# Two-layer cross attention: the first max row transfer of each half issued by ScalarE instead of SyncE

**Trace summary.** How to read it: one execution, slowest core, us unless ns; L and a number is a source line. 1 busy time by engine, 2 the same in 40 slices (tenths; PEclk the granted TensorE clock), 3 DMA queues, 4 the chain that set the end, 5 groups by cost and what they waited for, 6 DMA issues and landing times.

```text
span 299.1 us, 7263 instructions; the slowest of 8 cores (294.1 to 299.1 us)
## 1 busy us (share of the span) xinstructions
PE 278.6 (93%) x2842; PEld 244.1 (82%) x2842; DVE 186.5 (62%) x573; ACT 137.9 (46%) x311; POOL 60.5 (20%) x109
## 2 busy tenths in 40 slices
PE   5789899988899999989999999999999998899997
PEld 3588699767799988968999988898987887686875
DVE  4844577654327887865359787654498986217733
ACT  2644334682231276754322586654321267344760
POOL 2608436000039100000264000000390001040000
PEclk9999889699999999999999999999999999999999
DMA  7977684028738312562275311504583002570001
GB/s 213 286 251 159 167 195 130 20 65 201 173 92 206 86 25 50 115 188 66 48 189 126 83 71 39 137 24 97 116 190 72 23 2 61 105 168 4 5 2 41
DMA packets 22052, 32.10 MB, mean 107 GB/s; under 512 B 5596, under 2 KB 17338, under 8 KB 22011
## 3 DMA queue, kind: packets, MB, share of 16 engines
q1 hardware_dynamic: 17442, 22.66, 29.6%
q0 software_dynamic: 3552, 7.83, 11.3%
q10 hardware_dynamic: 1024, 1.15, 1.4%
HBM read 11.93 MB, written 0.57 MB: 42 GB/s over the span
## 4 chain that ended last, share of the span: by engine, by line
PE 68%; DVE 12%; DMA 10%; SPq 5%; ACT 4%; issue 2%; POOL 0%; DVEq 0%; POOLq 0%
PE ring_banks L1015 37%; PE outputs_pair L1168 8%; PE ring_banks L1145 7%; PE ring_banks L1129 7%; PE ring_banks L1025 4%; SPq L385 4%; DVE row_max L801 4%; DMA prob<-in_w_v_ip_dram 4%; DMA wq<-in_Wq_dram 3%; DVE prob L818 2%; ACT prob L608 2%; DMA xT_in<-in_xT_dram 2%; DMA ctx_in<-in_ctxT_dram 2%; PE ring_banks L1276 2%; PE outputs_pair L1129 1%
## 5 line engine op out<-in xcount | busy, mean ns | idle before, releaser
L1015 PE MATMUL ring_banks<-w_hi,ctx_hi 128*125 128x320 f32 (+1 forms) x128 | 41.8, 326 | 2.9 <-issue 1.6
L1145 PE MATMUL ring_banks<-q_st,k_st 103*125 103x224 f32 x240 | 43.0, 295 | 0.9 <-DVE k_lo L771 0.3
L818 DVE TENSOR_TENSOR prob<-ring_banks,semT 125x448 f32<-125x448 f32 x60 | 34.3, 618 | 10.5 <-PE ring_banks L1145 8.3
L1129 PE MATMUL ring_banks<-k_st,q_st 96*112 96x376 f32 (+1 forms) x130 | 38.2, 356 | 2.7 <-DVE row_max L806 0.9
L1168 PE MATMUL outputs_pair<-prob,val 125*17 125x112 f32 x1280 | 38.4, 265 | 2.2 <-ACT prob L608 1.9
L1015 PE MATMUL ring_banks<-w_lo,ctx_hi 128*125 128x320 f32 (+1 forms) x128 | 39.9, 312 | 0.0
L1015 PE MATMUL ring_banks<-w_hi,ctx_lo 128*125 128x320 f32 (+1 forms) x128 | 39.8, 311 | 0.0
L1145 PEld LDWEIGHTS ring_banks<-q_st,k_st 103*125 103x125 f32 x240 | 33.9, 191 | 6.6 <-issue 3.6
L608 ACT ACTIVATE prob<-prob 125x448 f32<-125x448 f32 x60 | 32.7, 577 | 12.9 <-DVE prob L818 12.7
L806 DVE CUSTOM_DVE_ANT_0 ring_banks<-ring_banks,sem_f 112x298 f32<-112x298 f32 x80 | 37.3, 466 | 0.0
L1168 PEld LDWEIGHTS outputs_pair<-prob,val 125*17 125x17 f32 x1280 | 29.2, 99 | 8.6 <-ACT prob L608 3.9
(11 more groups left out here) (145 smaller groups left out, 478.7 us busy)
## 6 DMA issues: line engine op xcount, KB each, us to landing
ctx_in<-in_ctxT_dram SPq DMA_DIRECT2D x4, 752.0 KB, 4.7
k_st<-k_hi POOLq DMA_DIRECT2D x16, 141.0 KB, 2.9
k_st<-k_hi SPq DMA_DIRECT2D x16, 141.0 KB, 2.5
q_st<-q_hi SPq DMA_DIRECT2D x24, 84.0 KB, 2.3
k_st<-k_hi POOLq DMA_DIRECT2D x16, 94.0 KB, 3.3
k_st<-k_hi SPq DMA_DIRECT2D x16, 94.0 KB, 3.0
q_st<-q_hi SPq DMA_DIRECT2D x24, 56.0 KB, 2.2
wq<-in_Wq_dram SPq DMA_DIRECT2D x2, 576.0 KB, 9.9
```

Source lines behind the costliest of these rows:

```text
L818: nc.vector.tensor_tensor(prob[0:CT, n % 2, c * GROUP_W:(c + 1) * GROUP_W].rearrange("p (h s) -> p h s", h=4), bank(b, "exp", 0, g, c)[0:C ...
L1015: last = nc.tensor.matmul(dst, *terms[t], start=(t == 0), stop=(t == n - 1))
L1129: last = nc.tensor.matmul(t[0:S, 0:TP], q_st[place][0:rows, p, r * S:r * S + S], k_st[place][0:rows, p, :], start=True, stop=True)
L1145: last = nc.tensor.matmul(t[0:CT, r * PAIR_W:r * PAIR_W + PAIR_W], k_st[place][0:K_EXP, p, c * CT:c * CT + CT], q_st[place][0:K_EXP, p, :] ...
```

**Timings so far.**

| what | before |
|---|---|
| time, median of 3 runs | 301.38 us (301.05 to 301.5) |
| profiled execution | 300.86 us, span of its slowest core 299.1 us |
| spans of the cores | 294.1 to 299.1 us |
| TensorE matmul busy | 278.6 us (93%) |
| VectorE busy | 186.5 us (62%) |
| ScalarE busy | 137.9 us (46%) |
| GpSimd busy | 60.5 us (20%) |
| chain that ended last | PE 68%, DVE 12%, DMA 10%, SyncE's queue 5%, ACT 4% |

**Task.**

```python
def layer(x, ctx, Wq, Wk, Wv, Wk_ip, Wv_ip, Wout, bout):
    q = x @ Wq
    k_text, v_text = text @ Wk, text @ Wv
    k_ip, v_ip = ip @ Wk_ip, ip @ Wv_ip
    text_out = softmax(q_h @ k_text_h.T / 4) @ v_text_h
    # layer 0: scores get 0.5 * sem, probabilities a spatial mask
    # layer 1: scores get a mask of boxes and dummy tokens
    ip_out = softmax(q_h @ k_ip_h.T / 4 + extra) @ v_ip_h
    return (text_out + ip_out) @ Wout + bout + x

x = layer(x, ctx, ...)      # layer 0
x = layer(x, ctx, ...)      # layer 1
```

**Modification.**

`MAX_ROWS_BY` names who issues each of the two row transfers of a half. The first goes from SyncE to ScalarE, right behind its copy of the maxima, 16 transfers in all (4 batches, 2 layers, 2 halves). The second and the list of steps stay.

```diff
-MAX_ROWS_BY = ("SP", "SP")
+MAX_ROWS_BY = ("ACT", "SP")
```

**Predicted.** The prediction took TensorE, busy 93% of the span, to bound the kernel. It summed 301.4 - 0.9 (earlier xT) + 1.4 (ScalarE's delays) = 301.9 us, 8 times in 10 between 300.3 and 303.6.

**Outcome.** The edit cost 0.88% of the run time.

The kernel with the change takes 303.8 us (median of 6 runs, 302.47 to 319.03) against 301.31 us before (6 runs, 300.15 to 301.5). The ratio is 1.0088, 95% interval 1.0056 to 1.0119: slower by 0.9%, some 2.6 us.

What follows compares the result with a forecast made beforehand.

Steps and rivals of the forecast that it cites:

- slower is the likeliest: Whole kernel: chance 0.43 for slower by over 0.2%, 0.30 for within 0.2%, 0.27 for faster by over 0.2%.
- ScalarE loses 0.4 to 0.85 us at each step: All 16 steps: ScalarE sees its copy finished (0.1 us), then issues (0.33 to 0.74 us); 6 to 14 us in all.
- five or six places: Where ScalarE runs exponentials back to back, attention waits; each passes some 0.25 us to TensorE, about 1.4 us together.
- the load of the next input xT lands 0.9 us earlier: SyncE's queue, 114.89 to 129.14 us: two issues fewer, taking 0.9 of TensorE's 1.23 us wait.
- 0.2 were to come from the first of the two rows: SyncE near 116.52 us: removing the first issue gains about 0.2 us, as the next issue also waits for exponentials.
- ScalarE has to wait for its own copy: At the 16 steps, rival tested afterwards: this stop holds most of the 2.5 us, 303.3 us or more; no chance given.
- the transfers suffer from being on two queues: At the row transfers, rival tested afterwards: cost spread over steps, 302.0 us with four, 303.2 with twelve; no chance given.

**Why the prediction missed: the direction was right, the cost of the four places was not.**

The main cause of the slowdown: ScalarE is held for 0.64 to 0.79 us by each issue of a row transfer but the first, which moves its next instruction by 0.7 to 0.9 us, and at four of the sixteen steps TensorE needs ScalarE's next output at once and loses 0.61 to 0.85 us at each of them, 2.9 us in all. With the issues at these four steps alone on ScalarE the kernel took 1.0094 (1.0067 to 1.0122) of the time before, and with the twelve others alone 0.998 (0.9949 to 1.0011); the change has 1.0088 (1.0056 to 1.0119).

- **Said: slower is the likeliest, 301.9 us, in a range up to 303.6.** Measured 303.8 us (303.24 us without the highest run). The direction was right, to which 0.43 was given; the size, +0.5 us for +2.6 us, was wrong, and the time lies at the far end of the range, 0.2 us outside it.
- **Said: ScalarE loses 0.4 to 0.85 us at each step.** Right, at the upper end and just beyond it (0.7 to 0.9 us): the gap from the copy's start to the next exponential went from 0.17 to 1.06 us near 276 us and from 0.39 to 1.12 us near 115 us. The bound that held was the price of the same transfer on SyncE (0.74 us at the median), not that of a plain load on ScalarE (0.33 us). The Trainium skill (Perfetto Trace Analysis, section "DMA Instruction — HWDGE (DVE, Sync)") says that the profiled window of such an issue ends when the sequencer is free for the next instruction; the trace agrees, as the next exponential begins 0.04 us after the issue ends (276.31 + 0.73 to 277.08).
- **Said: five or six places pass some 0.25 us each on to TensorE, 1.4 us in all.** This is the step that failed. Four places (near 114, 223, 275 and 281 us) pass 0.64, 0.85, 0.82 and 0.61 us on, 2.9 us in all: nearly the whole stop. The 0.25 us was taken from no row. Of the four places that were named, near 114, 176, 275 and 281 us, three paid. What had to be read was the distance between ScalarE's copy and the next matmul that needs a later output of ScalarE. Near 223 us, a place not named, the copy of the maxima is followed by that of the transposed text probabilities (`semT` in the profile), which ended at 224.26 us before, and the matmul that reads it began at 224.42; ScalarE is busy only 1.22 of the 4 us from 222 to 226, and yet the stop is paid in full. Near 176 us, a place that was named, ScalarE runs its exponentials back to back, but the next multiplication by the values comes later, and TensorE lost 0.1 us (175.34 to 178.96 before, 175.70 to 179.41 after).
- **Said: the load of the next input xT lands 0.9 us earlier, as SyncE has fewer rows to issue before it, and takes 0.9 of the 1.23 us that TensorE waits for it.** The mechanism was right, the size low on this core: the whole wait went, 1.4 us of the stretch (1.05 us at the median of the eight cores). It went for two reasons. SyncE issued the load 0.5 us earlier, counted from the transposition near 114 us (14.46 us behind it before, 13.93 after; 0.7 us earlier at the median), and TensorE itself arrived 0.64 us later, because of the stop near 114 us. With the issues at the twelve other steps alone on ScalarE, the wait was gone as well on the four cores where TensorE came no later than before, so the earlier load is enough. Of the 0.9 us, 0.2 were to come from the first of the two rows. They did not: SyncE's next issue, of keys, waits for ScalarE's exponentials, which the stop delayed, and it began 0.6 us later and not earlier. A little came back: from the end of the multiplications with xT to the next scores of heads near 153 us TensorE took 16.45 us for 16.19 us (136.84 to 153.29, and 136.78 to 152.97); what causes that stayed open.
- **The sum with measured terms**: 2.9 - 1.4 + 0.3 = 1.8 us on the two slowest cores, and read at once from that first transposition to the last multiplication 1.5 us (183.39 to 184.85), as TensorE makes up some 0.4 us between 230 and 275 us. The medians of the eight cores say 2.2 us (183.11 to 185.29), and the time 2.6 us, with an interval of 1.7 to 3.6 us. What is left lies before 110 us, where the cores of one execution stand up to 6 us apart and their granted clock falls at different times; it was not tied to the change.
- **Rivals.** That ScalarE has to wait for its own copy is not the cause: with that wait alone in place the ratio was 1.000 (0.9958 to 1.0042), and the gap only 0.28 us. That the transfers suffer from being on two queues is not: twelve of the sixteen pairs went out on two queues at a ratio of 0.998, and with both rows on ScalarE's queue it was 1.0412 (1.036 to 1.0463). A lower clock is not: the granted clock was 1.00 on all cores of both kernels from 80 to 290 us, where the stretches above lie.

That the change would free SyncE is borne out. The Trainium skill (DMA: Bandwidth & Descriptors, section "Issuing engines are not separate DMA queues") says that starting transfers on several engines saves only the sequencer's time for the issue; the trace agrees, as SyncE came to the load of xT by 0.7 us earlier at the median, about the length of one issue. Here the other engine computes, and that time had to be paid there, 0.64 to 0.79 us at each step.

**What to carry to other kernels.**

In this kernel an issue moved to a computing engine stopped that engine for the issue's full length, and the price was that of the same transfer where it was issued before. Take that price, then go through the places one by one, and for each read how soon the bottleneck engine needs the next output of the engine that is stopped; the busy share of that engine (46% here) did not tell it. Four steps of sixteen held the loss that could be seen, and a choice by step (the other twelve, ratio 0.998) shows none.

Look as well at the engine that is relieved. With both rows off SyncE it started a load of 752 KB some 11 to 14 us earlier, into the transfers of keys that other engines waited for, and 1.4 to 5.7 us were lost right behind, by core. The issues had also paced that queue. That the early load was the cause is argued from the order in time and not tested alone.

**What was not expected of the hardware.**

- ScalarE's first issue of a row transfer is much longer than the later ones: 1.36 or 1.63 us with four issues in all and 1.18 to 1.32 us with sixteen, against 0.64 to 0.79 us later on. The longer figures are those of the even cores. Where the first one falls on a tight place, it costs more: TensorE waited 1.1 us instead of 0.4 us there.
- The rows do not always land in the same time. In the kernel before, the first scores that need them, near 118 us, waited on none of the eight cores; with SyncE issuing both at the same distance from them, they waited 0.5 to 1.0 us on four cores when the issues at the twelve other steps were on ScalarE, and 0.5 to 0.8 us on three cores when ScalarE only waited for its own copy. The two issues ended only 1.4 us before these scores. On just these seven cores SyncE's issue behind the two rows took 0.98 to 1.63 us, on all others of these two runs 0.67 us; whether the two have one cause stays open.
